# Three waits at the end of an expert layer, and a transpose ahead of the up product

## The chip, the cores and the metric

One core of a Trainium2 chip runs the whole kernel. The metric is device time in microseconds (us) of one execution. The engines are TensorE (PE; its weight loads are listed as PEld), VectorE (DVE), ScalarE (ACT), GpSimd (POOL) and SyncE (SP). Each has its own program and its own queue; they meet only in semaphores. A q behind an engine's name marks what its sequencer does alone: register work, waits and drains.

## The reference

The input is one image of 32 channels, 128 x 128. A first block, a triangular-multiplication layer with several layer norms and gates, gives a new x. The second block is what this change touches: a mixture of experts over the rows of that x.

```
t = _to_tokens(x)                        # 32*128 = 4096 tokens of width 128
t = t + _L0_ffn_ref(_ln_t(t), ...)       # residual around the experts

logits = x @ W_g;  probs = softmax(logits);  top_w, top_idx = top_k(probs, 2)
h   = gelu(x @ w1[e] + b1[e])            # 128 -> 512, eight experts e
out = sum over the two chosen e of top_w * (h @ w2[e] + b2[e])   # 512 -> 128
```

All of it is float32. The kernel computes only the two experts that each token has chosen.

## The kernel before, in words

The first 187 us do the first block and the routing. Each token's row (128 values and a few side columns: its scale, its bias, its two weights and its two places) is written to memory in an order that puts rows of one expert together. The expert stage then works on 76 tiles of 128 rows (TILES). Tiles 0 to 37 (HALF) hold each token's first choice, tiles 38 to 75 its second. A tile never mixes experts, and which expert it has is read at run time (load_experts, four tiles at a time).

A tile passes these steps. Each is a small function that waits on a semaphore, computes, and signals:

- GpSimd gathers the rows of tiles 0 to 37 (L519). SyncE loads those of tiles 38 to 75 (L402), once the scatters of the first half that it needs have landed.
- x_normed (ScalarE, L978) normalises the rows, in tiles 0 to 37 alone.
- x_turn (TensorE, L784) transposes the tile into one of two banks, and x_copy (VectorE, L1337) copies it to xgT.
- w1_copy (ScalarE, L971) copies the expert's first weights to one of two buffers.
- up (TensorE, L791): four float32 products of 128x128, which the profile lists as eight weight loads and eight matmuls.
- add_b1 (VectorE, L1343) adds the bias over 512 columns, and gelu (ScalarE, L965) follows.
- down (TensorE, L800): four products again, so eight loads and eight matmuls, into one bank.
- add_b2 (VectorE): adds the second bias (L1353), then scales by the token's weight and adds to the row (L1358).
- scatter (GpSimd): an indirect DMA from a ring of 27 row buffers, to scratch memory for tiles 0 to 37 (L528), to the output for tiles 38 to 75 (L533).

The order of work is written out by hand. A helper called tiles runs, on each engine, a list of (step, ahead) pairs for t from -4 to 75: in turn t it calls each step of the list for tile t + ahead. An engine works strictly in that order, and a step that waits holds everything behind it on that engine.

```
tiles(pe,  expert_of, (up, 1), (x_turn, 2), (down, 0))
tiles(act, expert_of, (w1_copy, 2), (gelu, 1), (x_normed, 4))
tiles(dve, expert_of, (x_copy, 2), (add_b1, 1), (add_b2, 0))
```

So TensorE's turn is: up of tile t+1, turn of tile t+2, down of tile t. VectorE's is: copy of the transposed tile t+2, bias of tile t+1, result of tile t. Buffers are double, and `past` keeps a step from overwriting what is still read two tiles before.

SyncE's program ends with waits for the landing of the last 27 scatters (scattered). When an engine's program is over, it drains and joins an end barrier (listed under L47): the four others add to a semaphore, GpSimd waits until all four have come, and then releases them.

Of the kernel before, what the change touches and what calls it, by code (L numbers as in the profile page):

```python
# [27 lines left out]
TILES = 2 * HALF  # L28
# [17 lines left out]
def build(nc, x, z2, z3, conv_w, conv_b, ln_p, W_g, w1, b1, w2, b2, out):  # L46
    with ExitStack() as ctx:  # L47
# [225 lines left out]
        def load_experts(eng, expert_of, quad):  # L273

            _, vals = nc.values_load_multi_w_load_instructions(
                table[0:1, TILES + 4 * quad:TILES + 4 * quad + 4], engines=(eng.engine,), min_val=0, max_val=E_ - 1,
                skip_runtime_bounds_check_because="the entries are numbers of a segment's expert, 0 to 7")
            expert_of[quad] = vals

        def tiles(eng, expert_of, *stages):  # L280

            for t in range(-4, TILES):
                for quad in range(TILES // 4):
                    if quad not in expert_of and 4 * quad <= t + 3 < 4 * quad + 4:
                        load_experts(eng, expert_of, quad)
                for stage, ahead in stages:
                    if 0 <= t + ahead < TILES:
                        stage(t + ahead)
# [56 lines left out]
        def _(sp):  # L345
# [42 lines left out]
            for j in range(0, HALF, 2):  # L388
                _, vals = nc.values_load_multi_w_load_instructions(
                    table[0:1, HALF + j:HALF + j + 2], engines=(sp.engine,), min_val=0, max_val=HALF - 1,  # L390
                    skip_runtime_bounds_check_because="the entries are a permutation of the tiles' numbers")
                tile_of.extend(vals)
                for t in (HALF + j, HALF + j + 1):
                    needed = next(lo for lo, hi in zip(LO_OLD, HI_OLD) if t - HALF < hi)
                    for u in range(landed, needed):
                        scattered(sp, u)
                    landed = needed
                    if t - RING >= HALF:
                        scattered(sp, t - RING)
                    if t - LOADS >= HALF:  # L400
                        loaded_row(sp, t - LOADS)
                    sp.dma_start(row_of(t), brows.ap()[bass.ds(tile_of[t - HALF] * P, P), :])\  # L402
                        .then_inc(loaded[(t - HALF) % LOADS], 16)
# [146 lines left out]
        def _(pe):  # L550
# [225 lines left out]
            expert_of = {}  # L776
# [24 lines left out]
                                   w2s[:, bass.ds(e * F + k * P, P)], start=(k == 0), stop=(k == K_ - 1))  # L801
                mm.then_inc(s["fm2"], 1)

            tiles(pe, expert_of, (up, 1), (x_turn, 2), (down, 0))


        @block.scalar
        def _(act):
# [151 lines left out]
            expert_of = {}  # L960
# [18 lines left out]
                                   bias=x[:, P + BIAS_:P + BIAS_ + 1]).then_inc(s["fxn"], 1)  # L979

            tiles(act, expert_of, (w1_copy, 2), (gelu, 1), (x_normed, 4))


        @block.vector
        def _(dve):
# [346 lines left out]
            expert_of = {}  # L1332
# [26 lines left out]
                                         ALU.mult, ALU.add).then_inc(s["fy"], 1)  # L1359

            tiles(dve, expert_of, (x_copy, 2), (add_b1, 1), (add_b2, 0))


# [25 lines left out]
```

## Time and profile before

| | us |
|---|---|
| three runs | 355.63, 355.71 (median), 356.74 |
| the profiled execution, its own time | 356.18 |
| its span, first to last instruction | 354.4 |
| TensorE matmuls busy | 308.3 (87%) |
| TensorE weight loads busy | 259.0 (73%) |
| VectorE busy | 241.7 (68%) |
| ScalarE busy | 220.1 (62%) |
| GpSimd busy | 161.5 (46%) |

The shares are means over the whole span, which holds two very different halves; what the change is worth has to be read from the second. Times in the rows below count from the start of the span. A matmul's end is modelled, so the matmul row is no measure of how full TensorE is; the starts of the weight loads are better for that. The term granted clock is the share of TensorE's full clock of 2.4 GHz that the chip gave it; its other level is 1.2 GHz.

### The profile page before, as it was taken

What the parts mean: (1) busy time and instruction counts of PE and PEld (TensorE: products, weight loads), DVE (VectorE), ACT (ScalarE), POOL (GpSimd) and SP (SyncE); (2) the same over time, 40 slices, a digit from 0 to 9 for tenths busy, and PEclk for the clock granted to TensorE, in tenths of its full rate; (3) what the DMA queues carried; (4) which work ended last, traced back from release to release, by engine and by line L of the source; (5) the groups of instructions that cost most, each with busy time, mean ns of one, the idle gap of its engine ahead of it and who ended that gap; (6) DMA issues with size and microseconds to landing.
All of it is one profiled execution on the core that took longest, in us unless ns stands there. A gap on an engine that the chain in (4) does not pass through costs nothing.

```text
span 354.4 us, 7200 instructions
## 1 busy us (share of the span) xinstructions
PE 308.3 (87%) x2137; PEld 259.0 (73%) x2137; DVE 241.7 (68%) x649; ACT 220.1 (62%) x395; POOL 161.5 (46%) x177
## 2 busy tenths in 40 slices
PE   6999999799989899893042999999999999999991
PEld 4434797596779666551042999999999999999991
DVE  6767846657951137897981577777777777777771
ACT  2799929756975478653032577787776656565650
POOL 3240049460000003551215777777777777654552
PEclk9999999999999999999555799999999999999997
DMA  7880295000000391000051222223356366500000
GB/s 240 254 316 8 70 338 181 2 0 3 1 2 2 87 337 51 0 1 3 1 251 31 55 72 72 70 72 74 76 170 191 111 167 201 155 31 27 27 27 6
DMA packets 21086, 33.53 MB, mean 95 GB/s; under 512 B 5094, under 2 KB 14987, under 8 KB 20410
## 3 DMA queue, kind: packets, MB, share of 16 engines
q1 hardware_dynamic: 16282, 23.99, 21.7%
q0 software_dynamic: 4256, 9.08, 8.6%
q8 instruction: 19, 0.31, 0.4%
q14 instruction: 17, 0.14, 0.1%
q10 hardware_dynamic: 512, 0.00, 0.1%
HBM read 19.14 MB, written 14.99 MB: 96 GB/s over the span
## 4 chain that ended last, share of the span: by engine, by line
PE 71%; DVE 12%; issue 4%; ACT 4%; SPq 3%; DMA 3%; POOL 1%; POOLq 0%; DVEq 0%; ACTq 0%
PE bank L800 20%; PE bank L791 20%; DVE Z L1136 5%; PE bank L616 4%; DMA Z<-in_z 2%; PE bank L784 2%; PE bank L594 2%; PE bank L586 2%; PE bank L696 2%; PE bank L695 2%; PE bank L559 2%; PE bank L717 2%; PE bank L724 2%; PE bank L735 2%; PE bank L313 1%
## 5 line engine op out<-in xcount | busy, mean ns | idle before, releaser
L800 PE MATMUL bank<-Z,p2T 128*128 x608 | 84.6, 283 | 0.7 <-ACT p2T L965 0.5
L791 PE MATMUL bank<-xgT,p2T 128*128 128x128 f32 x608 | 82.8, 281 | 1.7 <-ACT p2T L971 1.4
L965 ACT ACTIVATE p2T<-p2T 128x512 f32<-128x512 f32 x76 | 47.9, 630 | 50.6 <-DVE p2T L1343 50.5
L791 PEld LDWEIGHTS bank<-xgT,p2T 128*128 128x128 f32 x608 | 75.6, 196 | 2.5 <-DVE xgT L1337 2.4
L800 PEld LDWEIGHTS bank<-Z,p2T 128*128 128x128 f32 x608 | 74.2, 192 | 3.7 <-issue 1.1
L1343 DVE TENSOR_TENSOR p2T<-bank,b1T 128x512 f32<-128x512 f32 x76 | 51.7, 681 | 0.5 <-issue 0.3
L971 ACT ACTIVATE p2T<-Z 128x512 f32 x76 | 46.6, 614 | 0.0
L1337 DVE COPY xgT<-bank 128x128 f32<-128x128 f32 x76 | 22.2, 292 | 25.8 <-PE bank L784 25.4
L250 POOL TENSOR_TENSOR XR<-XR,ZA 128x512 f32<-128x512 f32 x6 | 9.2, 1532 | 65.9 <-DVE ZA L245 65.9
L519 POOL DMA_INDIRECT ZA<-xrows,idx x31 | 30.1, 973 | 18.7 <-DVE idx L1329 9.6
L533 POOL DMA_INDIRECT out<-ZA x29 | 28.5, 981 | 21.6 <-DVE ZA L1358 18.1
L528 POOL DMA_INDIRECT brows<-ZA x31 | 31.2, 1007 | 9.4 <-issue 9.4
L616 PE MATMUL bank<-RS,Z 128*128 128x256 f32 x128 | 30.3, 384 | 2.6 <-issue 1.9
L1353 DVE TENSOR_TENSOR yb<-bank,b2s 128x128 f32<-128x128 f32 x76 | 22.2, 292 | 14.4 <-PE bank L800 10.3
L616 PEld LDWEIGHTS bank<-RS,Z 128*128 128x128 f32 x128 | 23.2, 190 | 7.7 <-issue 2.9
L1358 DVE SCALAR_TENSOR_TENSOR ZA<-yb,ZA 128x128 f32<-128x128 f32 x60 | 21.1, 352 | 2.1
L455 POOL TENSOR_TENSOR ZA<-ZA,mu 128x1024 f32<-128x1024 f32 x4 | 9.3, 2358 | 26.7 <-DVE mu L1114 26.7
L784 PE MATMUL bank<-ident,ZA 128*128 128x128 f32 x60 | 16.9, 281 | 5.1 <-ACT ZA L978 5.1
L978 ACT ACTIVATE ZA<-ZA 128x128 f32<-128x128 f32 x31 | 14.9, 480 | 7.7 <-DMA ZA<-xrows,idx 7.7
L841 ACT ACTIVATE sg<-bank 128x256 f32<-128x256 f32 x32 | 11.6, 381 | 12.9 <-PE bank L616 7.4
L1136 DVE TENSOR_TENSOR Z<-bank,ZA 128x256 f32<-128x256 f32 x32 | 17.3, 603 | 1.1 <-ACT ZA L889 1.1
L559 PE MATMUL bank<-Z,cenz 128*128 128x512 f32 x32 | 17.4, 632 | 0.5 <-DMA Z<-in_z 0.5
(248 smaller groups left out, 534.2 us busy)
## 6 DMA issues: line engine op xcount, KB each, us to landing
brows<-blank SPq DMA_DIRECT2D x1, 5016.0 KB
Z<-in_z SPq DMA_DIRECT2D x4, 1024.0 KB, 9.0
ZA<-brows SPq DMA_DIRECT2D x29, 132.0 KB
xrows<-XR SPq DMA_DIRECT2D x1, 2176.0 KB, 6.5
Z<-in_w SPq DMA_DIRECT2D x1, 2048.0 KB, 9.2
ZB<-brows SPq DMA_DIRECT2D x9, 132.0 KB
b2s<-in_b SPq DMA_DIRECT2D x1, 512.0 KB, 9.0
ZA<-xrows,idx POOLq DMA_INDIRECT x31, 2.6
```

The costliest lines, as they stand in the source:

```text
L519: pool.indirect_dma_start(out=row_of(t)[:, P:WIDE], out_offset=None, in_=xrows.ap(), in_offset=bass.IndirectOffsetOnAxis(ap=idx[:, t:t + 1 ...
L528: pool.indirect_dma_start(out=brows.ap(), in_=x, in_offset=None, out_offset=bass.IndirectOffsetOnAxis(ap=to[:, P + TO_B:P + TO_B + 1], axi ...
L533: pool.indirect_dma_start(out=out_rows, in_=x[:, ROW:WIDE], in_offset=None, out_offset=bass.IndirectOffsetOnAxis(ap=to[:, P + TO_OUT:P + T ...
L559: pe.matmul(bank[cen_bank[g]][:, :], cenz[:], Z23[:, g // 8, 4 * (g % 8):4 * (g % 8) + 4, :] .rearrange("p i j -> p (i j)"), start=True, s ...
L616: mm = pe.matmul(o[:, 256 * h:256 * h + 256], z[:, 2 * m + h, :], RS[:, a:a + 2].rearrange("p s q c -> p (s q c)"), start=True, stop=True)
L784: pe.transpose(bank[t % 2][:, 0:P], row_of(t)[:, 0:P], ident[:]).then_inc(s["ftx"], 1)
L791: mm = pe.matmul(bank[2 + n % 2][:, k * P:(k + 1) * P], w1t[:, n % 2, k * P:(k + 1) * P], xgT[:, n % 2, :], start=True, stop=True)
L800: mm = pe.matmul(bank[6 + n % 2][:, 0:P], hg[:, n % 2, k * P:(k + 1) * P], w2s[:, bass.ds(e * F + k * P, P)], start=(k == 0), stop=(k == K ...
L965: act.activation(hg[:, n % 2, :], hs[:, n % 2, :], ACT.Gelu).then_inc(s["fge"], 1)
L971: act.activation(w1t[:, n % 2, :], w1s[:, bass.ds(e * F, F)], ACT.Copy).then_inc(s["fw1"], 1)
L1136: dve.tensor_tensor(Z23[:, :, :, 4 * n:4 * n + 4].rearrange("p h c j -> p h j c"), pair(n)[:, 0:2], gates(n, 1, 3), ALU.mult).then_inc(s[" ...
L1343: dve.tensor_tensor(hs[:, n % 2, :].rearrange("p (k t) -> p k t", k=K_), bank[2 + n % 2][:, :].rearrange("p (k t) -> p k t", k=K_), b1T[:, ...
```

## The change

The order of TensorE's list is changed: in turn t it now transposes tile t+2 first, then multiplies up of tile t+1, then down of tile t. And three engines get one more wait, behind everything else in their programs: for the landing of the scatter of tile 75, the last one, as SyncE's program has already.

```diff
@@ -801,7 +801,8 @@
-            tiles(pe, expert_of, (up, 1), (x_turn, 2), (down, 0))
+            tiles(pe, expert_of, (x_turn, 2), (up, 1), (down, 0))
+            scattered(pe, TILES - 1)
@@ -979,6 +980,7 @@
             tiles(act, expert_of, (w1_copy, 2), (gelu, 1), (x_normed, 4))
+            scattered(act, TILES - 1)
@@ -1359,6 +1361,7 @@
             tiles(dve, expert_of, (x_copy, 2), (add_b1, 1), (add_b2, 0))
+            scattered(dve, TILES - 1)
```

## Rows read from the trace of the kernel before

**Rows 1.** The page's chain that ended last, by line, shares of the span.
```profile
PE bank L800 20%; PE bank L791 20%; DVE Z L1136 5%; PE bank L616 4%; DMA Z<-in_z 2%; PE bank L784 2%; PE bank L594 2%; PE bank L586 2%; PE bank L696 2%; PE bank L695 2%; PE bank L559 2%; PE bank L717 2%; PE bank L724 2%; PE bank L735 2%; PE bank L313 1%
```
**Rows 2.** Busy us (and instructions) by stretch: PE, PEld, DVE, ACT, POOL, PEclk, DMA.
```profile
190.00:200.00 10.00, 5.88 (x26) 5.22 (x27) 2.00 (x5) 4.05 (x8) 7.57 (x9) 0.52 0.23 56
...
203.06:342.23 139.17, 139.06 (x1209) 136.39 (x1207) 108.62 (x284) 94.36 (x176) 97.73 (x99) 1.00 0.34 98
```
**Rows 3.** Timeline of a steady stretch: start, duration, what, [idle before <-releaser].
```profile
255.14 0.97 PEld L791 LDWEIGHTS bank<-xgT,p2T 128*128 128x128 f32 x8
...
255.47 0.29 DVE L1353 TENSOR_TENSOR yb<-bank,b2s 128x128 f32<-128x128 f32 x1 [0.22 <-PE bank L800]
255.80 0.35 DVE L1358 SCALAR_TENSOR_TENSOR ZA<-yb,ZA 128x128 f32<-128x128 f32 x1
...
256.44 0.29 DVE L1337 COPY xgT<-bank 128x128 f32<-128x128 f32 x1 [0.29 <-PE bank L784]
256.65 0.68 DVE L1343 TENSOR_TENSOR p2T<-bank,b1T 128x512 f32<-128x512 f32 x1
257.03 0.97 PEld L791 LDWEIGHTS bank<-xgT,p2T 128*128 128x128 f32 x8
...
257.37 0.63 ACT L965 ACTIVATE p2T<-p2T 128x512 f32<-128x512 f32 x1 [0.55 <-DVE p2T L1343]
...
257.92 0.14 PEld L784 LDWEIGHTS bank<-ident,ZA 128*128 128x128 f32 x1
...
258.14 0.97 PEld L800 LDWEIGHTS bank<-Z,p2T 128*128 128x128 f32 x8
...
259.92 0.14 PEld L784 LDWEIGHTS bank<-ident,ZA 128*128 128x128 f32 x1
...
260.04 0.97 PEld L800 LDWEIGHTS bank<-Z,p2T 128*128 128x128 f32 x8
```
**Rows 4.** Timeline of the last tile: its up, its add_b1, its down.
```profile
343.12 0.97 PEld L791 LDWEIGHTS bank<-xgT,p2T 128*128 128x128 f32 x8
...
344.43 0.69 DVE L1343 TENSOR_TENSOR p2T<-bank,b1T 128x512 f32<-128x512 f32 x1 [0.21 <-PE bank L791]
...
345.93 0.97 PEld L800 LDWEIGHTS bank<-Z,p2T 128*128 128x128 f32 x8 [0.73 <-issue]
```
**Rows 5.** Timeline of the first tiles.
```profile
193.05 0.49 ACT L978 ACTIVATE ZA<-ZA 128x128 f32<-128x128 f32 x1 [0.74 <-DMA ZA<-xrows,idx]
...
194.18 1.78 PEld L791 LDWEIGHTS bank<-xgT,p2T 128*128 128x128 f32 x8 [1.63 <-DVE xgT L1337]
...
194.35 0.49 ACT L978 ACTIVATE ZA<-ZA 128x128 f32<-128x128 f32 x1 [0.29 <-DMA ZA<-xrows,idx]
...
195.84 0.23 PEld L784 LDWEIGHTS bank<-ident,ZA 128*128 128x128 f32 x1
...
196.85 1.78 PEld L791 LDWEIGHTS bank<-xgT,p2T 128*128 128x128 f32 x8 [0.78 <-DVE xgT L1337]
```
**Rows 6.** Timeline of the end: the last two results and the last two scatters.
```profile
345.87 0.35 DVE L1358 SCALAR_TENSOR_TENSOR ZB<-yb,ZB 128x128 f32<-128x128 f32 x1
...
347.01 0.98 POOL L533 DMA_INDIRECT out<-ZB  x1 [1.02 <-DVE ZB L1358]
...
347.56 0.35 DVE L1358 SCALAR_TENSOR_TENSOR ZB<-yb,ZB 128x128 f32<-128x128 f32 x1
350.85 0.99 POOL L533 DMA_INDIRECT out<-ZB  x1 [2.86 <-issue]
```
**Rows 7.** Line L47, the end barrier: engine, operation, duration in ns, first and last start.
```profile
L47 PEldq DRAIN  x1: 805/805/805, 346.3 to 346.3; - x1
...
L47 POOLq DRAIN  x1: 3540/3540/3540, 350.6 to 350.6; - x1
...
L47 SPq DRAIN  x1: 7/7/7, 353.3 to 353.3; - x1
```
**Rows 8.** DMA queues from 346 to 354.4: queue, kind, packets, MB, share.
```profile
q0 software_dynamic: 96, 0.06, 2.3%
```

## The prediction

> **What bounds the kernel now.** I read the chain that ended last first: the two expert products, down (L800) and up (L791), are by far its largest lines [rows 1]. So the stage that counts is the loop over the 76 tiles. Next the table of stretches: from the down product of tile 2 at 203.06 to that of tile 73 at 342.23, 71 tiles, TensorE's matmul row is busy 139.06 of 139.17 us at the full granted clock of 1.00 (2.4 GHz), with 1207 weight loads, which is 71 x 17: eight for up, one for the turn, eight for down [rows 2]. That looks like a TensorE at its limit, but matmul ends are modelled and cover short holes. The timeline shows the holes. Eight loads of up take 257.92 - 257.03 = 0.89 us, 0.111 each, and an up follows an up after 257.03 - 255.14 = 1.89 us when nothing is late; 17 x 0.111 gives the same. But down sometimes starts 0.22 after the turn's load (258.14 after 257.92) and sometimes 0.12 (260.04 after 259.92) [rows 3]. The mean beat is 139.17/71 = 1.960, so 0.07 us per tile, 5.0 us over the 71, is not weight loading [rows 2, 3].
>
> What makes down late is seen by following one tile. Its up starts at 255.14; add_b1 starts at 256.65, gelu at 257.37, and down at 258.14: 3.00 us from up to down [rows 3]. Between them TensorE itself has up, turn, the older tile's down, the next up, the next turn: a beat of 1.89, a product of 0.89 and a turn of 0.11, 2.89. So two neighbouring holes together must be 0.11, or 0.055 per tile. That is most of the 0.07, and explains why 0.22 and 0.12 alternate. Within the 3.00, add_b1 starts 1.51 after up. VectorE does x_copy first, in its own order, and x_copy waits for the turn that stands behind up: it starts at 256.44, and add_b1 0.21 later [rows 3]. The last tile has no turn and no x_copy behind its up. There add_b1 starts 344.43 - 343.12 = 1.31 after up, and down 345.93 - 343.12 = 2.81 after it [rows 4]. So x_copy costs the chain 0.20.
>
> **The change, part by part.** *Turn in front of up.* The number of instructions stays: 76 turns, 76 ups, no DMA. After it, x_copy of tile t+2 runs during up of t+1, and VectorE waits for up alone. The chain becomes that of the last tile, 2.81 [rows 4]. TensorE's path from up to its own down loses one turn (down, turn and up lie between, not turn, down, up and turn): 1.89 + 0.89 = 2.78 [rows 3]. Two neighbouring holes must then be 0.03 instead of 0.11: 0.015 per tile instead of 0.055, a gain of 0.040. The other 0.015 of the 0.07 (lone holes, expert numbers being loaded) I leave as it is. 71 x 0.040 = **2.8 us**. Bounds: 0, if the chain doesn't get shorter, and 5.0, if every hole closes [rows 2, 3]; 2.8 is built on the 2.81 that the last tile has shown, so I take it.
>
> What could be late next. VectorE now does add_b2 (two operations), x_copy, add_b1 in that order behind a down. If add_b2 starts as long after a down's first load as add_b1 after an up's, 1.31, then its second operation comes 0.33 later (255.80 after 255.47), x_copy another 0.33, and add_b1 0.21 after that: 2.18 [rows 3, 4]. The next up's first load is a product and a turn behind the down's, 1.00, and its add_b1 1.31 later, 2.31. So x_copy fits with 0.13 to spare. On ScalarE, the row's normalisation and w1_copy follow gelu; all come 0.20 earlier with it, and the up that wants them comes no more than 0.07 earlier per tile.
>
> A rule differs on how much is there to win. The Trainium skill, Trainium Kernel Development and Optimization, section Performance Expectations, says that a trace's distance to the limit is read from the busy share of weight loads, not of matmuls. Here that row is 136.39 of 139.17, so by it at most 2.8 us could be won and not 5.0. The trace shows why the two differ: loads overlap, so a hole of 0.11 shows as less idle time. My sum goes by the starts.
>
> *The first tiles.* Up of tile 1 starts at 196.85, a turn late: turn 1 sits behind up 0 (195.84), and up 1 waits for its copy. Row 1 was normalised from 193.05 on (0.49 long), row 2 from 194.35, so turn 1 can run before up 0 at 194.18, and turn 2 at 195.84 where turn 1 stands [rows 5]. Up 1 then starts 0.2 later, at 196.05: 0.80 earlier. But this stretch is at a granted clock of 0.52, mostly the lower level of 1.2 GHz [rows 2], and the clock's rise need not move: work brought forward there runs at half pace, so half of it remains, **0.4 us**. Bounds: 0 (up 0 held a little by turn 1) and 0.8 (the rise comes earlier too).
>
> *The three waits.* They stand behind the last instruction of TensorE, ScalarE and VectorE; nothing is queued behind them but the end barrier, and nobody waits for these engines there but GpSimd, which collects all four. SyncE drains at 353.3, right after the last scatter has landed. GpSimd's own drain begins at 350.6 and takes 3.54, to 354.1 [rows 7]. So three engines that wake at about 353.1 and then drain, for 0.81 us at the longest (TensorE, with products then still to end) [rows 7], are there by 353.9, under the cover of GpSimd's drain. Cost **nothing**; with that cover gone, up to 0.6.
>
> Whether they gain anything is the open question. GpSimd starts a scatter 0.79 after VectorE's result (347.01 after 345.87 + 0.35). The last one starts 2.94 after it (350.85 after 347.56 + 0.35), with 2.86 of idle time that nothing in the profile explains [rows 6]. It is also the only one for which all three engines already stand at the end barrier. The trace does not say whether that is the reason: bounds 0 and 2.94 - 0.79 = 2.15, plus up to 0.8 if GpSimd's drain too shrinks to where SyncE's is (354.1 to 353.3) [rows 6, 7]. GpSimd's program is unchanged, and TensorE's drain, from 346.3 on, did not hold the scatter at 347.01 [rows 6, 7], so I take **0**.
>
> The Trainium skill, Runtime: NRT & Kernel Launch, section Instruction fetch mechanics, says that a taken branch out of the loaded pages makes an engine wait for a fetch by DMA; that would make the late scatter a matter of GpSimd's own end and leave the waits without effect. The trace does not bear it out: from 346 on only the software queue moved packets, none of an instruction queue [rows 8].
>
> **Sum.** 2.8 + 0.4 + 0 = 3.2 us. The profiled execution took 356.18 (span 354.4), 0.47 above the median of 355.71; against itself it would come to 353.0, and on the median's scale the forecast is **352.5 us**, its own range 350.3 (5.0 and 0.4) to 354.6 (0.4, and a quarter of 2.8).
>
> **The rivals.** *B, the end shortens too:* the waits keep three engines out of the barrier, and the last scatter starts after 0.79 like the others: 352.5 - 2.15 = 350.4, or 349.5 with the drain. For it: the unexplained 2.86, at the one place where the barrier is occupied. Against: semaphore waits in mid-program hold nobody up.
>
> *C, VectorE eats the gain:* x_copy behind add_b2 misses its 0.13 and add_b1 starts as late as before. Then the beat stays at 1.960: about 355.3 with the first tiles' 0.4. For it: the margin is thin. Against: it holds in the durations of rows 3.
>
> *D, slower:* the turn of tile t+2, now ahead of up of t+1, waits for ScalarE's normalised row in tiles 0 to 37. That makes a ring: turn to up 0.11, up to add_b1 1.31, to gelu 0.72, gelu 0.63, the normalisation 0.49 behind it: 3.26 for two tiles, against two beats of 3.78 [rows 3 to 5]. It decides from 0.52 of delay on, and makes the loop slower than now from 0.66 on (two beats of 1.96). At 0.2 beyond that, 36 tiles lose 0.1 each: +3.6, less 1.4 won in the second half and 0.4 at the start: 357.5. For it: ScalarE does three operations per tile there. Against: it idles ahead of every gelu (0.55 in the row at 257.37 [rows 3]).
>
> **How the numbers follow.** Chances: forecast 0.46, B 0.32, C 0.16, D 0.06. The range, 349.4 to 354.6, holds the forecast's own range, B, and the part of C (0.02) in which the end shortens; C's rest and D, 0.20, are left out. 0.3% of 355.71 is 1.07 us, about what a measurement can tell: faster is below 354.64. Forecast, B and that part of C lie there: 0.80. Same is the rest of C, 0.14; slower is D, 0.06.
>
> **What would show it.** In the profile after, down should start 0.11 to 0.14 behind its neighbour in every tile without the alternation, the beat should be about 1.92, add_b1 should wait for up and not x_copy, and up 1 should start near 196.05. Late downs behind an add_b1 that starts right after x_copy mean C; turns waiting for ScalarE mean D; the last scatter 0.8 after VectorE means B. The forecast is wrong if 71 beats still take over 138 us, or if the loop gains and the end gives it back.

## The result, and the profile after

| | before | after |
|---|---|---|
| median of 4 runs, us | 356.06 (355.63 to 356.74) | 352.40 (352.38 to 352.89) |
| the profiled execution | 356.18 | 352.89 |
| its span | 354.4 | 351.1 |

The ratio of the times is 0.9905, 95% interval 0.9882 to 0.9927: 3.7 us faster by the medians, 3.3 us by the two profiled spans. The forecast was 352.5.

First the table of busy time by stretch. Its columns are those of [rows 2]; the second stretch again runs from the down product of tile 2 to that of tile 73.

```profile
190.00:200.00 10.00, 6.64 (x31) 6.05 (x32) 2.25 (x6) 4.90 (x10) 7.57 (x9) 0.54 0.24 55
202.43:338.94 136.51, 136.44 (x1210) 136.14 (x1209) 109.71 (x286) 94.76 (x176) 97.95 (x100) 1.00 0.35 100
```

The 71 tiles took 139.17 and now take 136.5: a beat of 1.923 instead of 1.960, 2.66 us in all. The same work is done at the same clock (1.00); what has gone is time between the weight loads.

The timeline of a steady stretch shows where:

```profile
257.31 0.14 PEld L784 LDWEIGHTS bank<-ident,ZA 128*128 128x128 f32 x1
257.42 0.97 PEld L791 LDWEIGHTS bank<-xgT,p2T 128*128 128x128 f32 x8
...
258.05 0.35 DVE L1360 SCALAR_TENSOR_TENSOR ZA<-yb,ZA 128x128 f32<-128x128 f32 x1
258.32 0.97 PEld L800 LDWEIGHTS bank<-Z,p2T 128*128 128x128 f32 x8
258.32 0.28 DVE L1339 COPY xgT<-bank 128x128 f32<-128x128 f32 x1
258.73 0.69 DVE L1345 TENSOR_TENSOR p2T<-bank,b1T 128x512 f32<-128x512 f32 x1
259.21 0.14 PEld L784 LDWEIGHTS bank<-ident,ZA 128*128 128x128 f32 x1
259.32 0.97 PEld L791 LDWEIGHTS bank<-xgT,p2T 128*128 128x128 f32 x8
259.46 0.63 ACT L966 ACTIVATE p2T<-p2T 128x512 f32<-128x512 f32 x1 [0.38 <-DVE p2T L1345]
260.23 0.97 PEld L800 LDWEIGHTS bank<-Z,p2T 128*128 128x128 f32 x8
```

Follow the tile whose up starts at 257.42. The turn is ahead of it (257.31), so x_copy (258.32) is over when up's result comes. add_b1 starts at 258.73, 1.31 after up instead of the 1.51 of [rows 3]. gelu starts at 259.46 and down at 260.23, 2.81 after up instead of 3.00. TensorE's own path to that down is an up, the older tile's down, a turn and the next up: 2.78. So down still comes a little late: 0.13 after the up's eighth load here (which starts at 259.32 + 7 x 0.111), and over the loop 0.14 and 0.12 in turn, where loads that nothing holds up are 0.111 apart. The holes of 0.22 and 0.12 in turn are gone.

The first tiles, in the timeline:

```profile
192.54 0.18 PEld L784 LDWEIGHTS bank<-ident,ZA 128*128 128x128 f32 x1 [5.50 <-ACT ZA L979]
193.70 0.18 PEld L784 LDWEIGHTS bank<-ident,ZA 128*128 128x128 f32 x1 [0.97 <-ACT ZA L979]
194.28 1.78 PEld L791 LDWEIGHTS bank<-xgT,p2T 128*128 128x128 f32 x8 [0.40 <-issue]
...
196.15 1.83 PEld L791 LDWEIGHTS bank<-xgT,p2T 128*128 128x128 f32 x8
...
199.60 0.97 PEld L791 LDWEIGHTS bank<-xgT,p2T 128*128 128x128 f32 x8
```

Turn 1 now runs at 193.70, ahead of up 0 at 194.28, and up 1 follows at 196.15 without the 0.78 of idle time in [rows 5]. The whole stage begins a little later in this execution (turn 0 at 192.54 against 192.37 before), yet down of tile 2 is at 202.43 instead of 203.06.

The end, by the timeline and by line L47:

```profile
344.27 0.35 DVE L1360 SCALAR_TENSOR_TENSOR ZB<-yb,ZB 128x128 f32<-128x128 f32 x1
347.56 0.99 POOL L533 DMA_INDIRECT out<-ZB  x1 [2.95 <-issue]
```

```profile
L47 POOLq DRAIN  x1: 3545/3545/3545, 347.3 to 347.3; - x1
...
L47 DVEq COMPARE_BRANCH  x1: 63/63/63, 349.7 to 349.7; - x1
...
L47 DVEq DRAIN  x1: 17/17/17, 350.0 to 350.0; - x1
...
L47 PEldq DRAIN  x1: 8/8/8, 350.0 to 350.0; - x1
```

The three added waits do what they say: those engines wake at 349.7, with the landing, and their drains shrink to 8 to 17 ns. GpSimd's drain still ends at 350.9 (347.3 + 3.55), after all of them, so the waits cost nothing. They bring nothing either: the last scatter again starts 347.56 - 344.62 = 2.94 after VectorE's result, as in [rows 6]. From down of tile 73 to the end of the span it is 12.17 us before (354.4 - 342.23) and after (351.1 - 338.93). So the 3.3 are 2.66 (the 71 tiles) and 0.63 (what lies ahead of them, 203.06 - 202.43).

### The profile page after: what moved, and what is told of

Same layout as the page of the kernel before. It is cut to its first block, busy times and chain, and to the rows that moved or that the text cites. A ratio compares the mean times of both kernels' runs of the same rounds, so it can differ in the third digit from the quotient of the medians.

```text
span 351.1 us, 7203 instructions
## 1 busy us (share of the span) xinstructions
PE 305.8 (87%) x2137; PEld 258.8 (74%) x2137; DVE 242.7 (69%) x649; ACT 220.6 (63%) x395; POOL 161.3 (46%) x177
## 4 chain that ended last, share of the span: by engine, by line
PE 71%; DVE 12%; ACT 4%; issue 4%; SPq 3%; DMA 3%; POOLq 0%; POOL 0%; DVEq 0%; ACTq 0%
PE bank L791 20%; PE bank L800 20%; DVE Z L1138 5%; PE bank L616 4%; DMA Z<-in_z 3%; PE bank L784 2%; PE bank L594 2%; PE bank L586 2%; PE bank L696 2%; PE bank L695 2%; PE bank L559 2%; PE bank L717 2%; PE bank L724 2%; PE bank L735 2%; PE bank L313 1%
## 5 line engine op out<-in xcount | busy, mean ns | idle before, releaser
L800 PE MATMUL bank<-Z,p2T 128*128 x608 | 82.1, 278 | 0.7 <-ACT p2T L966 0.6
L1345 DVE TENSOR_TENSOR p2T<-bank,b1T 128x512 f32<-128x512 f32 x76 | 52.6, 692 | 10.1 <-PE bank L791 3.7
```

The source lines that it names most:

```text
L800: mm = pe.matmul(bank[6 + n % 2][:, 0:P], hg[:, n % 2, k * P:(k + 1) * P], w2s[:, bass.ds(e * F + k * P, P)], start=(k == 0), stop=(k == K ...
L1345: dve.tensor_tensor(hs[:, n % 2, :].rearrange("p (k t) -> p k t", k=K_), bank[2 + n % 2][:, :].rearrange("p (k t) -> p k t", k=K_), b1T[:, ...
```

## The experiments

**One part at a time.** turn_only has the new order without the waits, waits_only the waits with the old order. The kernels of this and the next two experiments ran on one chip, beside 356.51 for the kernel before.

```diff
 turn_only, against the kernel before
-            tiles(pe, expert_of, (up, 1), (x_turn, 2), (down, 0))
+            tiles(pe, expert_of, (x_turn, 2), (up, 1), (down, 0))
 waits_only, against the kernel before (pe, act and dve)
+            scattered(pe, TILES - 1)
```

> The change without the three waits. Theory (the turn in front of up does all of it): 352.1 to 352.8 us, as the changed kernel's 352.4; beat of the loop 1.92; last scatter still 2.9 us behind VectorE's last result; GpSimd's drain still the last to end. Rival (the waits gave part of it): more than 0.5 us slower than the changed kernel.

> The change without the new order. Theory (the waits cost and give nothing): 355.6 to 356.4 us, as the kernel before; beat 1.96; add_b1 1.51 after the first load of up; last scatter 2.9 us late. Rival (the waits shorten or lengthen the end): 355.4 or less, or 356.7 or more.

turn_only: 352.12, ratio 0.9869 (0.9836 to 0.9903). waits_only: 356.33, ratio 0.9985 (0.9957 to 1.0012). In turn_only the 71 tiles run from 201.80 to 338.60, a beat of 1.927; its last scatter has the same idle time of 2.95. The 71 tiles of waits_only, in the columns of [rows 2], and its end:

```profile
202.97:342.39 139.42, 139.25 (x1210) 136.63 (x1209) 108.95 (x285) 94.37 (x176) 98.23 (x100) 1.00 0.34 98
```

```profile
351.01 0.99 POOL L533 DMA_INDIRECT out<-ZB  x1 [2.94 <-issue]
```

The order alone gives the whole gain. The waits alone give nothing that can be measured: the beat stays at 1.964, the last scatter is as late. That refutes rival B directly: engines standing in the end barrier are not what holds the last scatter.

These runs also show how much the stretch ahead of the loop, from turn 0 to down of tile 2, differs between executions of one order. The part of it at a granted clock of 0.50 (the level of 1.2 GHz), in the columns of [rows 2], for the kernel before, waits_only, the changed kernel, and after_memsets, a run further below with the new order:

```profile
192.37:199.62 7.25, 5.50 (x23) 4.83 (x24) 1.62 (x5) 3.56 (x7) 5.42 (x7) 0.50 0.20 48
193.17:198.62 5.45, 3.76 (x15) 3.10 (x16) 1.18 (x3) 2.47 (x5) 4.02 (x5) 0.50 0.24 51
192.54:199.28 6.74, 5.92 (x25) 5.33 (x26) 2.16 (x5) 3.69 (x8) 4.98 (x6) 0.50 0.22 52
192.84:198.16 5.32, 4.43 (x18) 3.88 (x19) 1.47 (x4) 2.59 (x6) 4.04 (x5) 0.50 0.24 54
```

The whole stretch takes 10.69, 9.80, 9.89 and 9.37. In waits_only, where the clock rises early, the old order is as quick as the changed kernel. The two runs in which the rise is almost equally far from turn 0 (5.45 and 5.32) differ by 0.43.

**Is it GpSimd's own drain?** The drain stands right behind the last scatter and begins (347.3) just before it (347.56). pool_wait puts a wait for the landing between the two, so that the drain cannot be issued while the scatter is pending.

```diff
 pool_wait, against the changed kernel, at the end of GpSimd's program
+            scattered(pool, TILES - 1)
```

> The changed kernel, and GpSimd too waits for the landing of the last scatter before its own drain. Theory P (GpSimd's drain, standing directly behind the last scatter, is what holds it back, and its 3.5 us): the last scatter starts 0.8 us after VectorE's last result, the drain after it is short, and the time is 349.4 to 350.4 us. Rival (place in GpSimd's program, or anything else that is not the drain behind it): the scatter stays 2.9 us late; 352.2 to 352.8, or up to 0.9 less if only the drain gets shorter.

Measured: 354.25, ratio 0.9928 (0.9901 to 0.9955), slower than the changed kernel and outside both expected ranges.

```profile
348.00 0.99 POOL L533 DMA_INDIRECT out<-ZB  x1 [2.95 <-issue]
```

```profile
L47 POOLq DRAIN  x1: 2280/2280/2280, 350.3 to 350.3; - x1
```

The scatter is late by the same 2.95, so the drain behind it is not the reason. And the drain, now begun after the landing, takes 2.28 us by itself; before, it ran beside the landing. The wait that cost the other three engines nothing costs GpSimd 1.3 us: from down of tile 73 (339.38) to the end of the span (352.9) it is 13.5 instead of 12.17. The medians are further apart (354.25 against turn_only's 352.12 on the same chip), but the rest lies ahead of the end, where the two kernels are alike.

**What is left in the loop?** In lead_one_more up and everything ahead of it run one tile earlier, so that the chain from up to down has a whole beat more. If the 0.13 holes behind 2.81 against 2.78 are all that is left, the beat falls to the spacing of 17 weight loads.

```diff
 lead_one_more, against the changed kernel
-            tiles(pe, expert_of, (x_turn, 2), (up, 1), (down, 0))
+            tiles(pe, expert_of, (x_turn, 3), (up, 2), (down, 0))
-            tiles(act, expert_of, (w1_copy, 2), (gelu, 1), (x_normed, 4))
+            tiles(act, expert_of, (w1_copy, 3), (gelu, 1), (x_normed, 4))
-            tiles(dve, expert_of, (x_copy, 2), (add_b1, 1), (add_b2, 0))
+            tiles(dve, expert_of, (x_copy, 3), (add_b1, 2), (add_b2, 0))
```

> The changed kernel with one tile more between up and its down: turn of t+3, up of t+2, down of t on TensorE, w1_copy of t+3 on ScalarE, x_copy of t+3 and add_b1 of t+2 on VectorE. Theory (what is left of the holes in front of down is the chain up, add_b1, gelu, down, 2.81 against 2.78): those holes close, beat 1.90 to 1.91, 0.9 to 1.6 us in the loop; the last tile's gelu also runs under the down of the tile before, 0.6 to 0.9 us at the end; 350.0 to 351.0 us. Rival (the rest of the holes has another cause, or VectorE or ScalarE gets in the way): beat stays at 1.92 or grows; 351.6 or more.

Measured: 349.44, ratio 0.9794 (0.9760 to 0.9828), faster than both kernels and than expected. Its 71 tiles, in the columns of [rows 2], and its last results:

```profile
202.38:336.88 134.50, 134.50 (x1209) 134.50 (x1208) 109.14 (x285) 101.08 (x173) 97.65 (x100) 1.00 0.35 102
```

```profile
340.55 0.35 DVE L1360 SCALAR_TENSOR_TENSOR ZB<-yb,ZB 128x128 f32<-128x128 f32 x1
340.94 0.98 POOL L533 DMA_INDIRECT out<-ZB  x1 [0.30 <-DVE ZB L1360]
343.84 0.99 POOL L533 DMA_INDIRECT out<-ZB  x1 [1.91 <-issue]
```

The beat is 134.50/71 = 1.894, and the weight-load row has no idle time left. So a beat more of lead closes all that the changed kernel's loop still lost, 136.5 - 134.5 = 2.0 us. By the prediction's sum the 2.81 against 2.78 is only about half of that, 0.015 per tile or 1.1 us. In the changed kernel's trace most beats are 1.89 and 1.92 in turn, and 1.2 of the 2.0 lie in the beats from the down of a tile with a number divisible by four to the next down (tile 8's takes 2.26). The engines load the next four expert numbers once in four tiles; that this is the reason is not shown. The end is shorter too: 10.5 from down of tile 73 (336.88) to the end of the span (347.4), instead of 12.17. The last scatter is 2.94 late again, though the scatter before it is over only at 341.92: it comes as long after VectorE's result as in the kernels above, and not as long after the end of the scatter before it.

**Is it x_copy's 0.20 that counts?** In each kernel x_copy was doubled: a second copy of the same bank into a tile that nobody reads. The doubled copy stands on the chain in the kernel before, and beside it in the changed one. This batch ran beside 355.94 for the kernel before.

```diff
 before_copy_twice and after_copy_twice, in x_copy
+                dve.tensor_copy(spare[:, n % 2, :], bank[n % 2][:, 0:P])
                 dve.tensor_copy(xgT[:, n % 2, :], bank[n % 2][:, 0:P]).then_inc(s["fxc"], 1)
```

> The kernel before with x_copy done twice, first into a spare tile that nobody reads. Theory (x_copy lies between up and add_b1): the chain from up to down grows by 0.21 to 0.29, from 3.00 to 3.21 to 3.29, against TensorE's 2.89; two neighbouring holes sum to 0.32 to 0.40, the beat is 2.05 to 2.09, and the time 6.5 to 9.5 us more than before. Rival (VectorE's place in the chain is not what makes down late; its engine is busy 78% of the loop and has room): the beat stays within 0.02 of 1.96.

> The changed kernel with x_copy done twice in the same way. Theory (x_copy is out of the chain but has only 0.13 to 0.20 to spare behind add_b2): add_b1 comes 0.0 to 0.16 later, the beat grows from 1.92 to 1.93 to 1.98, and the time by 0.5 to 4.5 us, about half of what the same copy costs the kernel before, or less. Rival (the copy costs the same wherever it stands): as much as in the kernel before, 6.5 us or more.

before_copy_twice: 364.54, ratio 1.0222 (1.0151 to 1.0293). after_copy_twice: 355.46, ratio 0.9984 (0.9952 to 1.0016). The 71 tiles of the one and then of the other:

```profile
204.48:351.00 146.52, 145.04 (x1207) 136.47 (x1207) 120.66 (x355) 94.37 (x176) 96.32 (x98) 1.00 0.33 93
```

```profile
202.63:341.81 139.18, 139.03 (x1208) 137.13 (x1208) 118.89 (x356) 94.34 (x176) 98.82 (x100) 1.00 0.35 99
```

A copy more, 0.20 on VectorE, costs the old order 146.52 - 139.17 = 7.35 us over 71 tiles, 0.104 per tile, which is half of 0.20: two neighbouring holes share it, as the prediction had it. In the new order it costs 139.18 - 136.51 = 2.67, 0.038 per tile, but not evenly. In most tiles of the changed kernel add_b1 starts 0.41 after x_copy (258.73 after 258.32), and a copy takes 0.20 of that, so a second one fits. In one tile of four VectorE also loads expert numbers (load_experts); there add_b1 starts 0.21 to 0.35 after x_copy, and a second copy makes it late. The timeline of after_copy_twice shows such a tile, and the next one:

```profile
254.46 0.97 PEld L792 LDWEIGHTS bank<-xgT,p2T 128*128 128x128 f32 x8
...
255.00 0.35 DVE L1362 SCALAR_TENSOR_TENSOR ZA<-yb,ZA 128x128 f32<-128x128 f32 x1
255.34 0.97 PEld L801 LDWEIGHTS bank<-Z,p2T 128*128 128x128 f32 x8
...
255.47 0.29 DVE L1340 COPY spare<-bank 128x128 f32<-128x128 f32 x1
255.68 0.28 DVE L1341 COPY xgT<-bank 128x128 f32<-128x128 f32 x1
255.88 0.68 DVE L1347 TENSOR_TENSOR p2T<-bank,b1T 128x512 f32<-128x512 f32 x1
256.35 0.97 PEld L792 LDWEIGHTS bank<-xgT,p2T 128*128 128x128 f32 x8
...
257.37 0.97 PEld L801 LDWEIGHTS bank<-Z,p2T 128*128 128x128 f32 x8
...
257.66 0.69 DVE L1347 TENSOR_TENSOR p2T<-bank,b1T 128x512 f32<-128x512 f32 x1
```

In the first, the copies start 0.47 after add_b2's second operation (255.00), where 0.27 is usual (258.32 after 258.05 in the changed kernel). add_b1 starts 0.20 after the second copy, not released by up (254.46): 1.42 after it, not 1.31. Down is at 257.37, 2.03 after the last one. In the next tile add_b1 (257.66) is again 1.31 after its up (256.35). Over tiles 8 to 71 every fourth beat is 2.08 in the mean, the others 1.91 to 1.94. This is rival C, made to happen in one tile of four, and it takes the whole gain back.

**What holds the last scatter?** The 2.15 us are still there, and no wait explains them. Two kernels on the base of lead_one_more: pool_pad puts four memsets behind the last scatter, drain_early a drain in mid-program.

```diff
 pool_pad, behind the last scatter
+            for k in range(4):
+                pool.memset(pad[:, k:k + 1], 0.0)
 drain_early, ahead of the scatter of tile 60
+                if t == 60:
+                    pool.drain()
```

> The kernel with one tile more of lead, and four small memsets on GpSimd behind the last scatter. Theory (the 2.1 us that the last scatter waits belong to the instruction that stands last in front of the branch at the end of GpSimd's program): the scatter starts 0.8 us or less after VectorE's last result, or right behind the scatter before it, and the 2.1 us fall on the memsets; the time changes by -2 to 0, as the drain's 2.3 us still follow. Rival (they belong to the last scatter itself): it stays 2.9 us late, and the time is that of the kernel with more lead, 0 to 0.3 us more.

> The kernel with one tile more of lead, and a drain on GpSimd ahead of the scatter of tile 60 as well. Theory (the 2.3 us of the last drain are its first use in the stage, code that has to be brought in): the last drain takes 1 us or less behind the last landing and the time is 0.5 to 1 us less. Rival (a drain always takes 2.3 us behind indirect DMAs): both drains take at least 2.2 us, the scatters of tiles 60 to 63 are late, TensorE does not notice, and the time stays within 0.3 us.

pool_pad: 349.48, ratio 0.9805 (0.9733 to 0.9878). drain_early: 348.86, ratio 0.9781 (0.9713 to 0.9850). Neither differs from lead_one_more's 0.9794. In pool_pad the last scatter is late as ever, and the memsets follow at once:

```profile
344.37 0.99 POOL L534 DMA_INDIRECT out<-ZB  x1 [1.91 <-issue]
345.34 0.21 POOL L549 MEMSET pad<- 128x1 f32 x4
```

So it is the scatter that is late, not GpSimd's last instruction. In drain_early, first the drain and the scatter behind it, then the last scatter:

```profile
L545 POOLq DRAIN  x1: 9877/9877/9877, 314.6 to 314.6; - x1
```

```profile
325.32 0.98 POOL L533 DMA_INDIRECT out<-ZA  x1 [8.90 <-issue]
...
344.63 0.99 POOL L533 DMA_INDIRECT out<-ZB  x1 [0.31 <-issue]
```

A drain behind 98 indirect transfers takes 9.88 us. The scatters behind it queue up and follow each other with 0.30 between them, the last one too. It starts 2.10 after VectorE's result (342.53); with 2.94 it would have started at 345.47, so the lateness is gone and not only hidden by the queue. The theory of the expectation fails: the last drain takes 4.38 us, so it isn't dear as the first one. The end gets shorter all the same: from VectorE's last result to the end it is 5.2 (347.7 - 342.53) against 6.5 in lead_one_more (347.4 - 340.90). The span doesn't show this because turn 0 came 1.7 later in this execution (193.95 against 192.27).

Next, does the lateness belong to a place or to a count? The gathers and scatters are 114 indirect transfers, and the late one is the 114th. after_six (on the changed kernel) and lead_six (on lead_one_more) put six small transfers of one row on GpSimd's queue ahead of the first gather. The kernel before took 356.43 here.

```diff
 after_six and lead_six; after_24 with range(24)
+            for k in range(6):
+                pool.dma_start(spill.ap()[k:k + 1, :], blank[0:1, :]).then_inc(moved[RING - 1], 16)
```

> The changed kernel with six small plain DMAs on GpSimd's queue, one row of zeros each to memory that nobody reads, while GpSimd waits ahead of the first gather. Theory N (the late scatter is late as the 114th DMA that GpSimd issues): the 114th is now the scatter of tile 69, which waits 2.1 us more, the last scatter starts 0.8 us after VectorE's last result, and the time is 1.6 to 2.3 us less than the changed kernel's. Rival L (it is late as the last of GpSimd's DMAs): no scatter ahead of it is late, the last one still starts 2.9 us after VectorE, and the time is that of the changed kernel within 0.4 us. Rival D (what counts is rows or bytes, of which six small DMAs bring few): the same as L.

> The kernel with one tile more of lead and the same six small DMAs. By N about 2 us less than with the lead alone (0.979 of before), 347 to 348 us where before takes 356; by L or D the same as with the lead alone, 0.979 to 0.982 of before.

after_six: 351.64, ratio 0.9877 (0.9830 to 0.9924). lead_six: 349.05, ratio 0.9800 (0.9763 to 0.9837). The last two scatters of after_six, then the late one of lead_six:

```profile
344.80 0.99 POOL L535 DMA_INDIRECT out<-ZB  x1 [3.20 <-issue]
346.09 0.98 POOL L535 DMA_INDIRECT out<-ZB  x1 [0.30 <-issue]
```

```profile
343.48 0.99 POOL L535 DMA_INDIRECT out<-ZB  x1 [2.18 <-issue]
```

In both the late scatter is now the last but one, and the last follows 0.30 behind. None of N, L and D had expected that. So it isn't late because it is the last, and not because it is the 114th transfer either, or tile 69's would be late. The last pair, beside 356.25 for the kernel before, takes 24 such transfers, or 24 memsets in their place.

```diff
 after_memsets, in the place of the small transfers
+            for k in range(24):
+                pool.memset(pad[:, k:k + 1], 0.0)
```

> The changed kernel with 24 instead of six small software DMAs ahead of the first gather. Six of them moved the scatter that starts late from the last one to the one before it. Theory D (the lateness comes when a fixed amount of rows has gone through GpSimd's queue, six small transfers counting for about one scatter): four times as many move it by three to six scatters, to one of the tiles 69 to 72, GpSimd's gaps of 0.9 us per tile take the 2.1 us in by the end, the last scatter starts 0.8 to 1.1 after VectorE's last result instead of 2.9, and the time is 349.8 to 351 against 352.4. Theory L (the lateness belongs to the end of the program): the last or the last but one is late still, and the time is 351.6 to 352.8.

> The changed kernel with 24 single-column memsets on GpSimd in the place of the 24 small DMAs: the program ahead of the scatters grows, nothing more goes through the queue. Theory D (amount through the queue): the last scatter is late by 2.9 us after VectorE's last result as in the changed kernel, 352.0 to 352.8. Theory F (the lateness comes at a fixed place of GpSimd's program, and six DMA instructions moved that place): another scatter is late than in the changed kernel, or none, and the time is 350 to 351.6.

after_24: 355.14, ratio 0.9956 (0.9927 to 0.9985). after_memsets: 352.67, ratio 0.9872 (0.9823 to 0.9921), with the last scatter 2.95 late as in the changed kernel. after_24, by the timeline:

```profile
180.46 12.55 POOL L541 DMA_DIRECT2D spill<-blank  x24
...
335.24 0.98 POOL L535 DMA_INDIRECT out<-ZA  x1 [3.41 <-issue]
...
348.70 0.35 DVE L1364 SCALAR_TENSOR_TENSOR ZB<-yb,ZB 128x128 f32<-128x128 f32 x1
349.85 0.98 POOL L535 DMA_INDIRECT out<-ZB  x1 [0.80 <-DVE ZB L1364]
```

```profile
L47 POOLq DRAIN  x1: 4228/4228/4228, 349.6 to 349.6; - x1
```

The late scatter has moved nine places forward, to 335.24, the 105th of the 114 gathers and scatters, and the last one starts 0.80 after VectorE. Theory D named three to six places, so the direction holds and its measure doesn't: one place for six small transfers and nine for 24 is not quite in proportion. Theory F falls with after_memsets: GpSimd's program got 24 instructions longer, as with the 24 transfers, and nothing moved. My time for after_24 (349.8 to 351) was wrong for another reason: issuing 24 transfers took GpSimd 12.55 us and held the first gather to 193.32, 4.2 later than the 189.08 of the changed kernel. From VectorE's last result to the end it is 354.1 - 349.05 = 5.05, against 351.1 - 344.62 = 6.48 in the changed kernel. So a last scatter that is on time is worth about 1.4 us here (1.3 by drain_early), not 2.15: GpSimd's drain, 349.6 to 353.8, becomes what ends last, with SyncE awake at 352.1.

## Why the prediction was right

- **The loop, 2.8: measured 2.66.** Every step of it is in the profile after: add_b1 1.31 after up, down 2.81 after up, 2.78 for TensorE's own path, a beat of 1.92. Only the alternation stays, smaller (0.14 and 0.12). The doubled copy in the kernel before shows that x_copy's place on the chain was the cause, and that a delay there costs a tile half its size. That lead_one_more closes all holes at 134.5 agrees with the split of the rest into 0.015 for the 2.81 against 2.78 and 0.015 for lone holes, most of which lie in one beat of four. The size is good to some tenths: in six executions with the new order (the changed kernel, turn_only, pool_wait, after_memsets, after_six, after_24) the loop takes 136.50 to 137.00, in two with the old one 139.17 and 139.42, so 2.2 to 2.9.
- **How much there was to win.** The prediction set the starts of the loads (5.0) against the Trainium skill's Trainium Kernel Development and Optimization, section Performance Expectations, by which the busy share of weight loads left 2.8. The change itself cannot tell them apart. lead_one_more can: the loop fell from 139.17 to 134.50, 4.67 us. The starts were right; the busy row, at 136.14 of 136.51 after the change, showed 0.4 left where 2.0 was still to be had. The trace decides against the share here.
- **The first tiles, 0.4: about right, as far as the runs can tell.** From turn 0 to down of tile 2 it was 10.69 (203.06 - 192.37) and is 9.89 (202.43 - 192.54), 0.80, the upper bound; as the stage began 0.17 later, 0.63 of it is in the span. Up 1 came at 196.15 (forecast 196.05) in a stretch that runs mostly at the lower level of 1.2 GHz: eight loads take 1.83 there and 0.97 from 199.60 on. But the clock rose at 199.28 instead of 199.62, and that can't be put down to the change: in waits_only, with the old order, it rose at 198.62, and the stretch took 9.80. Where the rise is almost equally far from turn 0 (waits_only and after_memsets), the new order is 0.43 quicker. So the part of the 0.80 beyond 0.4 goes with the clock's rise and is not shown to come from the order. No run took this stretch by itself.
- **The three waits, 0: right**, by waits_only. GpSimd's drain covered them, as said.
- **Rival B** falls with waits_only and with the 2.94 of the changed kernel. Its price was too high as well: about 1.4 (after_24, drain_early), not 2.15.
- **Rival C** did not come about. Its margin of 0.13 was read off too evenly: add_b1 leaves 0.2 to spare behind x_copy in most tiles and 0.15 or less in one of four. One more copy of 0.20 overruns it there.
- **Rival D** did not come about: the steady rows after are from the first half of the tiles, and there the turn stands 0.11 ahead of its up, with no wait for ScalarE. Only the first two turns wait for it.
- **The instruction fetch**, cited from the Trainium skill's Runtime: NRT & Kernel Launch, section Instruction fetch mechanics, is not the reason of the late scatter: after_memsets adds 24 instructions and moves nothing, small transfers move it.
- **Some luck** is in the 352.40 against 352.5. The loop gave 0.14 less than its term and the start 0.23 more, part of that by the clock, so the errors nearly cancel; single executions of the changed kernel differ by more than the 0.1 that is left.

**What stays open** is what the late scatter waits for. It isn't the barrier, GpSimd's drain, its place in the program or the plain number of transfers; it moves forward when more goes through the software queue ahead of it, and is gone behind an early drain. That it comes when a fixed amount has passed through that queue agrees with this, but its measure was not found. It is in both kernels alike, so the change's time doesn't depend on it.

## What to carry to other kernels

When an in-order engine waits for a product, ask what stands ahead of that wait in its own program: a small copy whose input is issued behind the product puts itself on the product's chain, and here issuing that input ahead cost nothing. Compare the chain of one tile with the bound engine's own path over the same steps: what the change takes off this difference, shared by the holes it spreads over, was the gain here, and one more tile of lead closed what was left. Look at more than one tile before trusting a margin: here one tile in four had less. Waits at the end of engines that already stood under a longer drain changed nothing, either way.

## What was not expected of the hardware

- GpSimd's drain is dear, and how dear depends on where it stands: 2.28 us when begun after the last landing (pool_wait), 9.88 us behind 98 indirect transfers in mid-program (drain_early), against 7 to 17 ns on the other four engines when they drain after the last landing.
- One indirect transfer near the end of its queue starts some 2 us late (2.94 after VectorE's result instead of 0.79), and six or 24 small transfers ahead of it move that delay to an earlier one.
- A small transfer is not cheap to issue on GpSimd: 24 of one row took 12.55 us, 0.52 each.
